# Where the bias of two linear layers is added in a four-layer graph network kernel

## The diff under test

The rows with the four biases are loaded spread over the 125 partitions. The linear layers lose their bias matmul, and the last product closes the sum. In layer 0, VectorE adds the bias row when it reads PSUM, and does relu and residual in one more operation over the group. In layer 1, `bias_rows` first makes each node's bias in four operations, and the read of PSUM adds it. Two zeroed tiles and a tile of ones go.

```diff
-        r0 = sb("r0", [128, D])
-        r1 = sb("r1", [128, D])
+        rows = sb("rows", [B, 4, D])
...
-            for o, i in ((r0[12:13, :], linb), (r1[0:1, :], bd), (r1[1:2, :], bc), (r1[12:13, :], bs), (r3[2:3, :], bmsg)):
+            for o, i in ((r3[2:3, :], bmsg),):
                 act.dma_start(o, i.rearrange("(a d) -> a d", a=1)).then_inc(S["ld_w"], 16)
+            for k, i in enumerate((bd, bc, bs, linb)):
+                act.dma_start(rows[:, k, :], i.rearrange("(a d) -> a d", a=1).partition_broadcast(B).rearrange("p a d -> p (a d)")).then_inc(S["ld_w"], 16)
...
-            def linear(k, g, terms, bias):
+            def linear(k, g, terms):
...
                     for i, (lhs, base, w) in enumerate(terms):
-                        nc.tensor.matmul(o, lhs[:, (base + b) * B:(base + b + 1) * B], w, start=(i == 0), stop=False)
-                    ones = countsT[:, (g * GB + b) * B:(g * GB + b + 1) * B] if k else ones_f[:, :]
-                    last = nc.tensor.matmul(o, ones, bias, start=False, stop=True)
+                        last = nc.tensor.matmul(o, lhs[:, (base + b) * B:(base + b + 1) * B], w, start=(i == 0), stop=(i == len(terms) - 1))
                 return last
...
-            step(v.memset(r0[:, :], 0.0))
-            step(v.memset(r1[:, :], 0.0))
...
-            step(v.memset(ones_f[:, :], 1.0))
...
+            def bias_rows(g):
+                blk = slice(g * GB, (g + 1) * GB)
+                for k, to in ((0, y), (1, yc)):
+                    last = v.tensor_tensor(to[:, :, :], rows[:, k, :].unsqueeze(1).to_broadcast([B, GB, D]),
+                                           counts[:, blk, k].unsqueeze(2).to_broadcast([B, GB, D]), ALU.mult)
+                step(last)
+                step(v.tensor_tensor(y[:, :, :], y[:, :, :], yc[:, :, :], ALU.add))
+                step(v.tensor_tensor(y[:, :, :], y[:, :, :], rows[:, 2, :].unsqueeze(1).to_broadcast([B, GB, D]), ALU.add))
+
             def relu_add(k, g, xs):
                 dve.wait_ge(S["lin_ready"], k * G + g + 1)
-                v.scalar_tensor_tensor(y[:, 0:4, :], dn[0][0:B, :].rearrange("p (b d) -> p b d", d=D), 0.0,
-                                       xs[0:B, g * GB:g * GB + 4, :], ALU.max, ALU.add)
-                v.scalar_tensor_tensor(y[:, 4, :], dn[1][0:B, 0:D], 0.0, xs[0:B, g * GB + 4, :], ALU.max, ALU.add)\
-                    .then_inc(S["lin_free"], 1)
+                add = y[:, :, :] if k else rows[:, 3, :].unsqueeze(1).to_broadcast([B, GB, D])
+                v.tensor_tensor(y[:, 0:4, :], dn[0][0:B, :].rearrange("p (b d) -> p b d", d=D), add[:, 0:4, :], ALU.add)
+                v.tensor_tensor(y[:, 4, :], dn[1][0:B, 0:D], add[:, 4, :], ALU.add).then_inc(S["lin_free"], 1)
                 dve.wait_ge(S["lin_free"], k * G + g + 1)
+                step(v.scalar_tensor_tensor(y[:, :, :], y[:, :, :], 0.0, xs[0:B, g * GB:(g + 1) * GB, :], ALU.max, ALU.add))
...
                 v.tensor_tensor(hg[:, :], cT[:, g * GW:(g + 1) * GW], agg[:, :], ALU.subtract).then_inc(S["h_ready"], 1)
+                bias_rows(g)
                 relu_add(1, g, xb)
```

More of the change, by code:

```diff
@@ L186, in program @@
         ident_bf = sb("ident_bf", [128, 128], BF16)
-        ones_f = sb("ones_f", [128, B])
         tri = sb("tri", [128, 128])
@@ L871, in linear @@
                     for i, (lhs, base, w) in enumerate(terms):
-                        nc.tensor.matmul(o, lhs[:, (base + b) * B:(base + b + 1) * B], w, start=(i == 0), stop=False)
-                    ones = countsT[:, (g * GB + b) * B:(g * GB + b + 1) * B] if k else ones_f[:, :]
-                    last = nc.tensor.matmul(o, ones, bias, start=False, stop=True)
+                        last = nc.tensor.matmul(o, lhs[:, (base + b) * B:(base + b + 1) * B], w, start=(i == 0), stop=(i == len(terms) - 1))
                 return last
             def l0_linear(g):
-                return linear(0, g, [(hT, g * GB, nwT[:, :])], r0[:, :])
+                return linear(0, g, [(hT, g * GB, nwT[:, :])])
             l0_linear(0).then_inc(S["lin_ready"], 1)
@@ L957, in l1_linear @@
             def l1_linear(g):
-                linear(1, g, [(hg, 0, w1[:, 0, :]), (agg, 0, w1[:, 1, :]), (xT, g * GB, w1[:, 2, :])], r1[:, :]).then_inc(S["lin_ready"], 1)
+                linear(1, g, [(hg, 0, w1[:, 0, :]), (agg, 0, w1[:, 1, :]), (xT, g * GB, w1[:, 2, :])]).then_inc(S["lin_ready"], 1)
             def l2_rows(n, g):
```

## The computation

```python
# layer 0: new_w comes from a small recurrent cell
agg = segment_sum(x[src], dst, num_segments=3125)
h = x + agg
return relu(h @ new_w.T + lin_b)

# layer 1: one of two weights per edge, and a self term
m_data = X[src] @ W_data.T + b_data
m_ctrl = X[src] @ W_control.T + b_control
msg = where((edge_types == 0)[:, None], m_data, m_ctrl)
agg = segment_sum(msg, dst, num_segments=3125)
return relu(agg + (X @ W_self.T + b_self))
```

## Baseline

| | |
|---|---|
| time, median of 3 runs | 1387.51 us (1385.94 to 1389.95) |
| the profiled execution's own time | 1387.62 us, span 1385.8 us |
| busy: TensorE, VectorE, ScalarE | 84%, 56%, 44% of the span |
| chain that ended last: TensorE, VectorE, ScalarE, issue, DMA | 50%, 39%, 6%, 3%, 2% |
| bias matmuls (L874) from 700 to 960 us | 80 records, 15.3 us busy |
| TensorE busy from 840 to 945 us | 105.00 of 105.00 us, granted clock 1.00 |
| TensorE busy from 675 to 700 us | 13.23 of 25.00 us, granted clock 0.82 |

### Profiler output for the unedited kernel

How to read it: one execution, slowest core, us unless ns; L and a number is a source line. 1 busy time by engine, 2 the same in 40 slices (tenths; PEclk the granted TensorE clock), 3 DMA queues, 4 the chain that set the end, 5 groups by cost and what they waited for, 6 DMA issues and landing times.

```text
span 1385.8 us, 24347 instructions
## 1 busy us (share of the span) xinstructions
PE 1163.8 (84%) x9944; PEld 870.8 (63%) x9944; DVE 778.5 (56%) x931; ACT 605.8 (44%) x2314; POOL 153.5 (11%) x163
## 2 busy tenths in 40 slices
PE   0135888888898887759689999999999999999994
PEld 0014676776676665547566777777777777766763
DVE  5589999999999999988362001211000042223343
ACT  4664898889898888747311100000000000023232
POOL 1021232322222222123000000000000000000000
PEclk9757899989899999989989999999999999999997
DMA  5532665666666645236635565468888888744430
GB/s 123 114 79 98 186 233 193 223 191 233 187 220 200 233 160 214 109 132 234 241 95 167 176 194 181 144 213 288 308 287 305 295 298 301 230 147 136 140 98 19
DMA packets 130975, 264.24 MB, mean 191 GB/s; under 512 B 18997, under 2 KB 77535, under 8 KB 127833
## 3 DMA queue, kind: packets, MB, share of 16 engines
q1 hardware_dynamic: 126499, 252.87, 54.6%
q10 hardware_dynamic: 4334, 9.39, 2.9%
HBM read 180.63 MB, written 81.60 MB: 189 GB/s over the span
## 4 chain that ended last, share of the span: by engine, by line
PE 50%; DVE 39%; ACT 6%; issue 3%; DMA 2%; SPq 0%; DVEq 0%; ACTq 0%
PE banks L951 39%; DVE arena L1193 8%; DVE arena L1191 8%; DVE arena L1159 6%; DVE arena L1224 4%; DVE arena L1155 2%; DVE r_t L1150 2%; PE banks L872 2%; PE banks L764 1%; DMA sim_sum<-arena 1%; PE banks L818 1%; ACT countsT L505 1%; ACT arena L518 1%; DVE arena L1148 1%; DVE arena L1168 1%
## 5 line engine op out<-in xcount | busy, mean ns | idle before, releaser
L951 PE MATMUL banks<-arena 125*128 125x375 bf16 (+3 forms) x2600 | 422.9, 323 | 6.1 <-DVE arena L1259 4.6
L951 PEld LDWEIGHTS banks<-arena 125*128 125x128 bf16 (+1 forms) x2600 | 297.3, 115 | 126.8 <-issue 4.0
L744 PE MATMUL banks<-arena 128*128 128x375 bf16 x650 | 223.1, 357 | 88.3 <-issue 29.9
L518 ACT CAST arena<-banks 128x750 bf16<-128x750 f32 (+1 forms) x225 | 167.5, 745 | 87.5 <-PE banks L747 74.8
L627 ACT COPY arena<-banks 128x375 f32<-128x375 f32 (+1 forms) x48 | 17.8, 423 | 350.6 <-PE banks L951 350.6
L747 PE MATMUL banks<-arena 128*128 128x125 bf16 x650 | 154.2, 237 | 0.0
L746 PE MATMUL banks<-arena 128*128 128x125 bf16 x650 | 154.1, 237 | 0.0
L722 PE MATMUL gx<-arena 125*128 125x364 bf16 x425 | 81.8, 351 | 72.6 <-DVE arena L1159 72.5
L1191 DVE TENSOR_TENSOR arena<-iota,countsT 128x4992 bf16<-128x4992 bf16 (+2 forms) x50 | 137.9, 2759 | 3.2 <-PE cnt L751 3.2
L1193 DVE TENSOR_TENSOR arena<-arena,countsT 128x4992 bf16<-128x4992 bf16 (+2 forms) x50 | 137.9, 2758 | 1.7
L744 PEld LDWEIGHTS banks<-arena 128*128 128x128 bf16 x650 | 70.2, 108 | 106.3 <-issue 57.9
(11 more groups left out here) (233 smaller groups left out, 1525.5 us busy)
## 6 DMA issues: line engine op xcount, KB each, us to landing
arena<-sim_sum SPq DMA_DIRECT2D x50, 1562.5 KB, 6.7
arena<-count_all SPq DMA_DIRECT2D x50, 781.2 KB, 4.5
sim_sum<-arena SPq DMA_DIRECT2D x50, 562.5 KB, 2.8
arena<-in_edge_attr SPq DMA_DIRECT2D x24, 952.0 KB
count_all<-arena SPq DMA_DIRECT2D x25, 781.2 KB, 4.2
count_ctrl<-arena SPq DMA_DIRECT2D x25, 781.2 KB, 5.9
arena<-count_ctrl SPq DMA_DIRECT2D x25, 781.2 KB, 4.4
sim_sum<-arena SPq DMA_DIRECT2D x25, 437.5 KB, 2.5
```

What stands on the lines that cost most here:

```text
L518: nc.scalar.copy(st_c[b % 2][:, :, lo:hi, :], ps[:, 0:hi - lo, B:3 * B].rearrange("p c (m n) -> p m c n", n=B)).then_inc(S["set_out"], 1)
L744: nc.tensor.matmul(to[:, 0:3 * B].rearrange("p (k n) -> p k n", n=B), hot[:, SRC, i, :], hot[:, HI:CTL + 1, i, 0:B], start=first, stop=Fal ...
L951: last = nc.tensor.matmul(to[h][:, 0:HALF[h]].rearrange("p (b n) -> p b n", n=B), lhs, piece[:, lo:hi, r, :], start=(s == 0 and p3 == 0), ...
```

## A guess before measuring

TensorE was taken as the limit where the change acts, with VectorE becoming it for groups 2 to 4 of the first layer. 1387.5 - 5.5 - 1.9 = 1380.1 us; predicted 1380.2 us, 1377.3 to 1384.0 us in 8 of 10 cases.

## On the chip

New time over old: 0.9969, so close to no change.

| | before | after |
|---|---|---|
| time, median | 1387.33 us (8 runs, 1385.94 to 1389.95) | 1383.60 us (8 runs, 1381.34 to 1385.22) |
| ratio | | 0.9969, 95% interval 0.9959 to 0.9978 |
| the profiled execution's own time, its span | 1387.62 us, 1385.8 us | 1384.73 us, 1382.9 us |
| TensorE, VectorE busy | 1163.8 us, 778.5 us | 1154.4 us, 802.0 us |
| share of the chain: TensorE, VectorE | 50%, 39% | 48%, 40% |

The change makes the kernel 3.7 us faster, 0.31% (0.22% to 0.41% by the interval).

The account below looks back on a forecast made before the run.

Parts of the forecast that it names:

- Layer 1, -5.5 us forecast: Second layer's pass, TensorE without a gap: dropping 25 blocks' bias matmuls at 0.22 us each gives 5.5 us, all on the path.
- VectorE's added operations: Second layer: four more operations of about 0.83 us and one in relu_add per group fit beside TensorE's work.
- Layer 0, -1.9 us forecast: First layer's stage: TensorE saves 1.1 us a group, but VectorE limits groups 2 to 4, so -1.9 us, not -5.5 us.
- VectorE's chain, longer by one operation: First layer, groups 2 to 4: relu to dependent matmuls grows from 8.96 to about 9.85 us, above TensorE's step of 9.2 us.
- The forecast's first term: First layer's stage, group 0: its linear layer without the bias matmul gives 1.1 us.
- The rest, 0 forecast: Outside both layers' terms: at the start, fewer memsets save some tenths, spread loads may take them back; counted as 0.
- The strongest way to end slower: Opening: four spread loads of 125 rows hold VectorE up over 7.4 us; at 3 us each about 1392 us; slower 0.04.
- the three memsets less: Start of the kernel, on VectorE: three memsets fewer save some tenths of a us.

## Looking back

### Why the prediction was right in direction and too large

The forecast added up to 7.4 us less (5.5 us from layer 1, 1.9 us from layer 0, nothing elsewhere, from 1387.5 us); 3.7 us came, 1387.33 to 1383.60 us. The main cause of the gain is the 25 bias matmuls that TensorE no longer does in layer 1's linear layers: TensorE runs there without a gap, a linear layer of five blocks takes 3.28 us instead of 4.37 us, and the stretch from the first full pass to the last group of the last layer takes 561.4 us in all five kernels without these matmuls and 566.8 us in all three with them. The main cause of what is missing is the last stage: its instructions are the same, and it took 48.77 us instead of 45.85 us, as TensorE's granted clock stood at half for longer. That the time still lies inside the forecast's range is not owed to the forecast's steps: none of them speaks of the clock.

**Layer 1, -5.5 us forecast: right.** The forecast took the distance of starts, 0.22 us for each of 25 matmuls, and not the mean duration of 273 ns a record, of which each matmul has two. 5.45 us were measured. VectorE's added operations were said to fit beside TensorE's work, and they do: with layer 1's bias left out altogether the stretch is the same to 0.03 us.

**Layer 0, -1.9 us forecast: mis-sized.** The forecast said that VectorE's chain, longer by one operation, becomes the limit for groups 2 to 4, with 9.85 us from group 4's relu to the matmuls that read its features. It did, with 9.93 us (730.42 to 740.35), and 9.5 us from one chain to the next. The forecast's first term failed: group 0's linear layer was to give its whole 1.1 us. It ends 1.1 us earlier, and TensorE's next matmul, which stands behind a branch that skips the overflow code, starts only 0.24 us earlier, counted from the start of the building half's last 75 matmuls, as the gap grew from 4.75 us to 5.61 us (4.73 to 4.75 us in all five kernels with the bias matmul in layer 0, 5.53 to 5.61 us in all three without). A term that the forecast did not have made up for a part: in both kernels TensorE's clock stood at half until about 704.3 us, and the first piece pair, which starts 0.63 us later after the change (counted from the same point), ran less of its time at that clock and took 10.41 us instead of 11.05 us. So group 4's matmuls started 1.65 us earlier, where the forecast had 2.0 us. Behind them 0.75 us were lost again, with a gap of 0.55 us among those matmuls that the kernel before does not have. The stage is 0.90 us shorter in the trace after. With the bias of layer 0 alone moved to VectorE it is 1.30 us shorter, and that kernel measured 1387.06 us against 1386.85 us: nothing.

The two gaps are not explained by an experiment. For the first one the traces have a candidate: in all eight, two packets of 16 KB of the DMA queue of the kind "instruction" lie in it. The first starts 6.7 to 6.9 us after the start of the building half's last 75 matmuls, whether TensorE's linear layer ended 1.1 us earlier or not, and the next matmul starts 2.4 to 2.5 us after the start of the second. That fits a load of the code behind the branch; it was not tried. The Trainium skill, "Advanced Engine Details and Errata", section "Control Flow Timing", gives a compare-and-branch about 108 ns; the gap here is forty to fifty times that, so the branch's own time does not explain it.

**The rest, 0 forecast: the step that failed.** The sum took every microsecond that TensorE saves in the middle as one at the end. In the profiled execution the last 46 us of the kernel became 2.9 us longer, 48.77 us instead of 45.85 us, with no instruction changed there. TensorE waits 3.9 us ahead of the last group's message while ScalarE and VectorE finish the group before, and the granted clock falls to half. In the kernel before it was low from about 1352.9 to 1356.4 us, after the change from about 1346.0 to 1352.8 and again from 1363.0 to 1366.4 us, where the last message and gates run: 30 matmuls took 4.87 us instead of 4.00 us, the last gates 4.48 us instead of 2.84 us. With 22 matmuls of zeros added in TensorE's two waits there, the clock stayed at 1.00, and the last stage took 44.2 us in all three kernels so made. With the zeros, moving the bias of layer 1 alone gave 4.8 us (1384.78 to 1379.94 us); without them it gave 3.0 us (1386.85 to 1383.87 us). This difference of 1.9 us is clear of the scatter of the runs: drawn again at random from the recorded times, with repeats, it lies between 0.9 and 3.3 us in 95 of 100 draws. So the lower clock at the end takes more from the kernel with the shorter middle than from the one before, and not in the traced executions alone.

What stays open is why it does, and how much of the 2.9 us in the two traces is chance. In the five kernels without zeros the same instructions run in the last stage, and the clock fell 4.8 to 7.1 us after the end of the last group's run of 45 matmuls. In the two kernels with the old middle it fell 0.5 and 1.1 us after the message had begun, and stayed low for 3.4 us; in the three with the shorter middle it fell 0.7 to 1.3 us before, and stayed low for 6.8 us. Their last stages are 45.9 and 47.3 us against 48.3 to 48.8 us. But each is one trace, and five runs with layer 1's bias left out had a median 4.4 us below the kernel before, with an interval of 2.9 to 6.7 us. The Trainium skill, "TensorE: Matmul & The Clock Gate", section "What's actually happening", says that the gate's decisions run free of the program, so that the same kernel pays differently from execution to execution; by that rule the loss would be a matter of where the wait falls, not of the change's instructions. The traces agree in that the same wait of 3.9 us was followed by 3.4 us of low clock in one kernel's execution and 6.8 us in another's; that the gate is free of the program is not shown by any run here.

Even with the clock held up, the full change gave 5.0 us (1384.78 to 1379.80 us), hardly more than moving the bias of layer 1 alone, and not the 6.6 us that its stretches show (5.45 us, and 1.2 us for layer 0, 96.5 us as the mean of the five traces with the bias matmul there against 95.3 us of the three without). What layer 0 gains in the traces has not been found in any median. With five runs of each of the two kernels with zeros it can't be excluded either: the full change less layer 1's half is 0.1 us, and between -1.0 and 2.4 us by the same drawing.

**The strongest way to end slower**, four loads spread over 125 partitions that hold VectorE up at the start: nothing of it. VectorE starts its first long operation on the edge attributes at 18.50 us, before at 18.45 us. Nothing of the three memsets less is to be seen there either.

### What to carry to other kernels

Work taken from the engine that runs without a gap is worth the distance between the starts of its instructions, times their number; here that came out to 0.05 us, and VectorE, which was idle beside it, took the work at no cost. But follow the saving to the last instruction. Here TensorE waits again near the end and its clock falls there, and the end of the kernel took back nearly half of what the middle saved (3.0 us of 5.45 us were left). The 22 matmuls of zeros in two such waits gave 2.1 us to the kernel before and 3.8 us to the changed one, as much as the change itself.

### What the runs showed of the hardware

- The granted clock of TensorE stayed at 1.00 through the last group's work with matmuls of zeros in its waits, in all three kernels that had them; the last stage then agreed to 0.04 us (44.14, 44.15 and 44.18 us), where it otherwise spread over 2.9 us (45.85 to 48.77 us).
- Ahead of the matmul behind a skipped conditional part, TensorE stands for 4.73 to 5.61 us. Ending the work ahead of it 1.1 us earlier moved that matmul by 0.2 to 0.3 us only, in all three kernels that did so. Two packets of the DMA queue of the kind "instruction", 16 KB each and about 1 us long, lie in this gap in all eight traces. From 680 to 690 us the DMA engines are busy all the time (share 1.02 in the trace after, 340 GB/s); whether the gap waits for these packets was not tried.
